# Three-hop graph scores on eight cores: a carried set split into two halves at other units of a pass

### Which function is being tuned?

```python
all_emb = concatenate([user_emb, item_emb])          # 37,500 nodes x 64
acc = e = all_emb
for _ in range(3):                                   # 375,000 edges
    e = segment_sum(vals[:, None] * e[cols], rows, num_segments=37500)
    acc = acc + e
light_out = acc / 4
user_lm = 0.1 * ((phi3 @ phi4)[:, :1000] @ user_lm_T) + 0.9 * (phi2 @ user_lm_T)
gamma_id = sum(light_out[:12500][users] * light_out[12500:][items], axis=1)
gamma_lm = sum(user_lm[users] * item_lm[items], axis=1)
return 0.5 * gamma_id + gamma_lm
```

### What does the change do?

The set's work on VectorE is cut into two pairs of columns (`carry_pair`), done ahead of units 5 and 7 of each half body where the whole was done ahead of unit 3. TensorE spreads the columns behind unit 3 where it was unit 1, and sums the set in two halves (`sum_pair`) behind units 0 and 1 of the next half body, where it summed it whole behind unit 4. ScalarE copies the sums out, and stages the set that comes two sets later, ahead of its units 5 and 13, where it was 3 and 11. The last set of each hop now runs over into the next body or behind the tail. In the hop of level 0, TensorE and ScalarE get a third body written out.

```diff
--- before.py
+++ after.py
@@ -694,11 +694,12 @@
 
             def next_set(hop, i):
 
-                level, pair, earlier_pair, next_pair = hop
-                if i == 3 and earlier_pair:
+                level, pair, earlier_pair, this_pair, next_pair = hop
+                if i == 5 and earlier_pair:
                     take_sums(1)
-                    stage(level, pair * (2 * SET) + SET, 1)
-                if i == 11:
+                    if this_pair:
+                        stage(level, pair * (2 * SET) + SET, 1)
+                if i == 13 and this_pair:
                     take_sums(0)
                     if next_pair:
                         stage(level, (pair + 1) * (2 * SET), 0)
@@ -759,18 +760,17 @@
                     take(act, s_pass["act"], 1)
                     take(act, s_low[0], 16 * HALF_SETS)
                     tell(0)
-                    alone = (0, PAIRS[0], 1)[level]
+                    alone = (0, PAIRS[0] + 1, 1)[level]
                     for k in range(alone):
                         for h in range(BUFFERS):
-                            make_steps(h, hop=(level - 1, k, k > 0, level == LAST or k < alone - 1))
-                    if level == 1:
-                        take_sums(1)
+                            make_steps(h, hop=(level - 1, k, k > 0, k < PAIRS[level - 1], k < PAIRS[level - 1] - 1))
                     with act.Fori(alone, BODIES) as k:
                         for h in range(BUFFERS):
-                            make_steps(h, hop=(1, k, True, True) if level == LAST else None)
+                            make_steps(h, hop=(1, k, True, True, True) if level == LAST else None)
                     for h in range(TAIL):
-                        make_steps(h, more=(h < TAIL - 1), hop=(1, BODIES, True, False) if level == LAST else None)
+                        make_steps(h, more=(h < TAIL - 1), hop=(1, BODIES, True, True, False) if level == LAST else None)
                     if level == LAST:
+                        take_sums(0)
                         take_sums(1)
                     if level:
                         beyond(level - 1)
@@ -801,24 +801,25 @@
                 take(pe, s_hop_bank, 1)
                 pe.matmul(cols_bank[:, 0:n * P], ones_f[:, :], diag[:, h, 0:n, :].rearrange("p j e -> p (j e)"), start=True, stop=True).then_inc(s_cols, 1)
 
-            def sum_cols(h, n=SET):
-
-                take(pe, s_sel[h], 1)
-                take(pe, s_source_here[h], 1)
-                for j in range(n):
-                    first = j // MERGED * MERGED
-                    merged = range(first, min(first + MERGED, n))
+            def sum_pair(h, first, n=SET):
+
+                merged = range(first, min(first + MERGED, n))
+                if first == 0:
+                    take(pe, s_sel[h], 1)
+                    take(pe, s_source_here[h], 1)
+                for j in merged:
                     for of in merged:
                         pe.matmul(sums_bank[:, j * GROUP:(j + 1) * GROUP], sel[:, of, (j - first) * P:(j - first + 1) * P], carried[:, h, of, :], start=(of == first), stop=(of == merged[-1]))
                     last = pe.matmul(out_bank[0:GROUP, 0:DIM], carried[:, h, j, :], source[:, h, j, :], start=False, stop=False, skip_group_check=True)
-                last.then_inc(s_summed[h], 1)
+                if merged[-1] == n - 1:
+                    last.then_inc(s_summed[h], 1)
 
             def beyond(level):
 
                 columns = pe.value_load(rounds_i[0:1, level, 1:2], min_val=1, max_val=W - IN_PASS[level])
                 with pe.Fori(0, columns) as k:
                     spread_cols(0, 1)
-                    sum_cols(0, 1)
+                    sum_pair(0, 0, 1)
 
             def words_of_low(i):
 
@@ -849,7 +850,7 @@
                                              start=(pair == 0), stop=last_pair, tile_position=(0, j * WORD_LANES))
                 last.then_inc(s_masked_used[pair % 2], 1)
 
-            def read_body(level, n, more, carries=False):
+            def read_body(level, n, more, carries=False, sums_before=False, sums_behind=False):
 
                 for i in range(n):
                     take(pe, s_masked[i % 4], 1)
@@ -859,12 +860,13 @@
                         pe.sem_inc(s_word_of_used[i // UNITS], 1)
                     if i % 2:
                         own_words(level, i // 2, i == n - 1)
-                    if carries and i % 8 == 1:
+                    if i % 8 < 2 and (carries if i >= 8 else sums_before):
+                        sum_pair(1 - i // 8, i % 8 * MERGED)
+                    if carries and i % 8 == 3:
                         spread_cols(i // 8)
-                    if carries and i % 8 == 4:
-                        sum_cols(i // 8)
-                if carries and n < BODY:
-                    sum_cols(1)
+                if sums_behind:
+                    for first in range(0, SET, MERGED):
+                        sum_pair(1, first)
 
             def last_sum(t):
 
@@ -928,12 +930,12 @@
                     take(pe, s_pass["pe"], 1)
                     for i in range(AHEAD):
                         words_of_low(i)
-                    alone = PAIRS[0] if level == 1 else 0
+                    alone = (0, PAIRS[0] + 1, 1)[level]
                     for k in range(alone):
-                        read_body(level, BODY, True, carries=True)
+                        read_body(level, BODY, True, carries=(k < PAIRS[level - 1]), sums_before=(k > 0))
                     with pe.Fori(alone, BODIES) as k:
-                        read_body(level, BODY, True, carries=(level == LAST))
-                    read_body(level, TAIL * UNITS, False, carries=(level == LAST))
+                        read_body(level, BODY, True, carries=(level == LAST), sums_before=(level == LAST))
+                    read_body(level, TAIL * UNITS, False, carries=(level == LAST), sums_before=(level == LAST), sums_behind=(level == LAST))
 
                     take(pe, s_near, 1)
                     if level == LAST:
@@ -1128,12 +1130,15 @@
             def read_body(level, n, before=None, more=True, carries=False):
 
                 for i in range(n):
-                    if carries and i % 8 == 3:
-                        carry(level - 1, i // 8)
+                    if carries and i % 8 in (5, 7):
+                        carry_pair(level - 1, i // 8, i % 8 - 5)
                     coming = (i + AHEAD) % BODY
                     if coming in VECTOR_UNITS and (more or i + AHEAD < n):
                         spread_low(coming)
                     mask_words(level, i, before)
+                if carries and n < BODY:
+                    for first in range(0, SET, MERGED):
+                        carry_pair(level - 1, 1, first)
 
 
             dve.wait_ge(s_lm_pe, 4)
@@ -1173,38 +1178,42 @@
                     last = dve.tensor_scalar(mark_hi[:, b, j, :], iota[:, :], src_hi[:, b, j:j + 1], None, ALU.is_equal)
                 last.then_inc(s_mark[b], 1)
 
-            def carry(level, h, n=SET):
-
-                take(dve, s_cols, 1)
-                dve.tensor_tensor(to_trash[:, h, 0:n], trash_of[:, 0:n], c4[:, h, 0:n], ALU.subtract)
-                for j in range(n):
-                    first = j // MERGED * MERGED
+            def carry_pair(level, h, first, n=SET):
+
+                merged = range(first, min(first + MERGED, n))
+                spot = slice(first, merged[-1] + 1)
+                of_pair = slice(first * P, (merged[-1] + 1) * P)
+                if first == 0:
+                    take(dve, s_cols, 1)
+                    dve.tensor_tensor(to_trash[:, h, 0:n], trash_of[:, 0:n], c4[:, h, 0:n], ALU.subtract)
+                for j in merged:
                     until = (j - first + 1) * P
                     last = dve.scalar_tensor_tensor(sel[:, j, 0:until], cols_bank[:, first * P:first * P + until], c4[:, h, j:j + 1], before_set[:, MERGED * P - until:],
                                                     ALU.is_equal, ALU.mult, accum_out=earlier[:, h, j:j + 1])
                 settle(last)
 
-                settle(dve.scalar_tensor_tensor(moved[:, h, 0:n], earlier[:, h, 0:n], 0.0, to_trash[:, h, 0:n], ALU.is_gt, ALU.mult))
-                take(dve, s_dst_used[h], 1)
-                dve.tensor_tensor(dst[:, h, 0:n], moved[:, h, 0:n], c4[:, h, 0:n], ALU.add).then_inc(s_dst[h], 1)
-
-                for j in range(n):
-                    first = j // MERGED * MERGED
-                    until = min(first + MERGED, n) * P
-                    dve.tensor_scalar(sel[:, j, 0:until - first * P], cols_bank[:, first * P:until], c4[:, h, j:j + 1], None, ALU.is_equal)
+                if merged[-1] == n - 1:
+                    settle(dve.scalar_tensor_tensor(moved[:, h, 0:n], earlier[:, h, 0:n], 0.0, to_trash[:, h, 0:n], ALU.is_gt, ALU.mult))
+                    take(dve, s_dst_used[h], 1)
```

(16 more changed lines are left out.)

### What does the profiler show before the change?

The page is one execution under the profiler, slowest core; times in us unless marked ns, Lnnn a source line. Parts: engine busy times, 40 slices in busy tenths (PEclk is TensorE's granted clock), DMA queues, the critical chain, the costliest instruction groups (busy, mean ns, idle before and its releaser), DMA issues. The chain is left out here.

```text
span 1986.4 us, 21757 instructions; the slowest of 8 cores (1806.7 to 1986.4 us)
## 1 busy us (share of the span) xinstructions
PE 591.3 (30%) x6706; PEld 247.2 (12%) x6706; DVE 896.6 (45%) x1402; ACT 578.2 (29%) x797; POOL 949.5 (48%) x901
## 2 busy tenths in 40 slices
PE   0246651466631156766610111011111111111111
PEld 0201110122100012222210000000000001000000
DVE  5548897367988446666687105972000000000000
ACT  3147760356840045555400111011111111111111
POOL 1000005143016436665621667886666666676664
PEclk9987785567875567676755555555555555555555
DMA  7399950978920286675320110001111111111111
GB/s 218 134 252 274 291 140 1 238 183 210 280 69 1 42 185 142 136 142 131 77 69 6 24 24 17 16 21 23 23 25 24 20 24 22 24 24 21 24 24 16
DMA packets 68643, 179.98 MB, mean 91 GB/s; under 512 B 32381, under 2 KB 32381, under 8 KB 58093
## 3 DMA queue, kind: packets, MB, share of 16 engines
q1 hardware_dynamic: 33149, 149.54, 28.5%
q0 software_dynamic: 35296, 28.24, 8.7%
q10 hardware_dynamic: 144, 1.57, 0.2%
HBM read 149.08 MB, written 30.18 MB: 90 GB/s over the span
## 5 line engine op out<-in xcount | busy, mean ns | idle before, releaser
L718 ACT ACTIVATE work<-lists,step_bias 128x2048 f16<-128x2048 uint8 x207 | 400.6, 1992 | 221.3 <-ACTq L399 167.7
L1120 DVE SCALAR_TENSOR_TENSOR lists<-lists,digits,map_bank 128x1024 f32<-128x1024 uint8 x276 | 345.6, 1278 | 155.1 <-DVEq L399 148.4
L558 POOL DMA_INDIRECT work<-emb,last_idx x304 | 307.8, 1012 | 181.3 <-POOLq L399 92.5
L560 POOL DMA_INDIRECT work<-weights,last_idx x304 | 309.5, 1018 | 92.6 <-issue 78.9
L873 PE MATMUL bank<-work 128*64 128x64 f32 x608 | 101.2, 318 | 795.8 <-issue 554.0
L686 ACT ACTIVATE work<-work,last_cvr 128x64 f32<-128x64 f32 x304 | 89.1, 340 | 742.7 <-ACTq L399 400.6
L835 PE MATMUL map_bank<-work,step_map 64*32 64x512 f16 x3312 | 174.4, 500 | 250.1 <-PEq L399 179.9
L513 POOL DMA_INDIRECT weights<-work,dst x66 | 118.8, 1800 | 266.1 <-POOLq L399 220.9
L1438 DVE TENSOR_TENSOR light<-light,bank 64x256 f32<-64x256 f32 x1 | 0.4, 411 | 543.8 <-DVEq L399 543.8
L548 POOL DMA_INDIRECT found<-edge_records,at_i x72 | 79.0, 1097 | 337.0 <-POOLq L399 317.8
L873 PEld LDWEIGHTS bank<-work 128*64 128x64 f32 x608 | 77.1, 214 | 820.1 <-issue 820.0
(11 more groups left out here) (254 smaller groups left out, 772.4 us busy)
## 6 DMA issues: line engine op xcount, KB each, us to landing
lists<-row_low_digits SPq DMA_DIRECT2D x138, 512.0 KB
lists<-row_words SPq DMA_DIRECT2D x276, 128.0 KB
weights<-zeros SPq DMA_DIRECT2D x36, 512.0 KB, 12.4
work<-emb,last_idx POOLq DMA_INDIRECT x304
work<-weights,last_idx POOLq DMA_INDIRECT x304
edge_records<-lists SPq DMA_DIRECT2D x1, 4608.0 KB, 20.3
lists<-row_bits SPq DMA_DIRECT2D x3, 1536.0 KB, 11.5
lists<-vals SPq DMA_DIRECT2D x2, 1536.0 KB, 18.4
```

What stands on the lines that cost most here:

```text
L558: pool.indirect_dma_start(last_source[:, t, j, :], None, emb, bass.IndirectOffsetOnAxis(last_col(t, j), 0)).then_inc(s_last_got[t], 16)
L560: pool.indirect_dma_start(last_weight[:, t, j, :], None, weights[1], bass.IndirectOffsetOnAxis(last_row(t, j), 0)).then_inc(s_last_got[t], 16)
L718: act.activation(steps[:, b, :, :].rearrange("p r c -> p (r c)"), low[:, h, u * RUNS * RUN:(u + 1) * RUNS * RUN], ACT.Sign, bias=step_bias ...
L1120: dve.scalar_tensor_tensor(masked[level][:, i % 4, :], word_of[level][:, h, u * HALF_SETS * RUN:(u + 1) * HALF_SETS * RUN], digits[:, 0:1] ...
```

### What were the times without the change?

| what | value |
|---|---|
| time, median of 3 runs | 1977.87 us (1975.73 to 1996.77) |
| profiled execution: its time, and span of its slowest core | 1988.14 us, 1986.4 us |
| spans of the cores | 1806.7 to 1986.4 us |
| busy: VectorE, ScalarE, GpSimd, TensorE | 896.6, 578.2, 949.5, 591.3 us |
| masks of VectorE (L1120) in 500 to 550 us, level 1 behind its hops | 31 |
| masks of VectorE (L1120) in 850 to 900 us, level 2 with hops | 17 |
| granted clock, share of full speed, in those two stretches | 0.86, 0.74 |
| ScalarE step pattern (L718), mean | 1992 ns |

### What was predicted before the run?

No engine is full in passes with hops; an engine-changing chain between sums bounds them. About +2.9 us for each of 16 sets is 46 us, plus some 3, less a third for slack: 2009 us, range 1962 to 2034.

### What happened to the run time?

The kernel now needs 3.3% more time.

The changed kernel takes 2056.22 us (median of 4 executions, 2037.54 to 2077.67), the kernel before 1981.32 us (median of 4, 1975.73 to 1996.77). The ratio is 1.033, 95% interval 1.022 to 1.045: slower, and by more than the forecast 31 us (the medians are 75 us apart). A ratio that has an interval leaves out the executions in which one die was over 1% longer than the other at a lower clock, here the one of 2077.67 us; a ratio without an interval is that of the medians, since one side had no other executions.

The account below looks back on a forecast made before the run.

Parts of the forecast that it names:

- The mechanism: Passes with hops: ScalarE's step for unit 13 stands behind the sums' copy, TensorE wants it at unit 11; VectorE waits too.
- The total for a set: Passes with hops, 8 units: +4.6 + 0.9 + 0.3 - 2.9, about +2.9 us.
- the discount: A third taken off the summed loss for slack, above all GpSimd's gathers at each pass's start, which get two more units.
- 46 + 3 us: 46 us for 16 sets, 12 in level 2 and 4 in level 1, plus some 3 us for the final set.
- the chain: Engine-changing stretch between two sums in hop passes, 24.4 us per 8 units: TensorE's unit, masks, spreading, carry, masks, sums.
- the sets' price: Levels 1 and 2: about +2.9 us for each of 16 sets, 46 us together.
- the last set: End of the hop passes: the final set, now carried behind the tail, adds some 3 us.
- the wait: TensorE at unit 11 waits for ScalarE's step for unit 13, behind the copy of sums: 4.5 us more a set.
- the split: Second pair of sums stands behind one more own-words block (0.6 to 1.05 us); two carries need two handovers (0.3 us).
- masks that the halved sums would hide: VectorE masks during half sums, hiding one mask and one digit spread more (1.28 + 1.28 us) and about 0.3 us handover.
- The price of the halved carry: VectorE's carry in hop passes: two carries need two handovers, 0.3 us a set.
- The way to the other side: If TensorE doesn't wait for ScalarE's step, finer interleaving gains some 2 us a set: 1948 us; faster by over 1%: 0.17.

### Why the prediction had the direction and missed the size

The main cause of the loss is the place of ScalarE's copy of the sums, with the staging behind it. In the change they stand ahead of a step pattern that TensorE wants two units behind those sums, so both engines wait for sums, copy, staging and step in turn. With the copy and the staging two units later, and all else as changed, the pass of level 2 takes 268.7 us instead of 311.8 (kernel before: 274.4). With the copy and staging moved to such a place in the otherwise untouched kernel that pass takes 311.2 us, and the whole kernel 2.9% longer, against 3.3% for the full change.

- **The mechanism was right.** The prediction said that TensorE would wait for the step of unit 13 behind the copy, and VectorE then for the columns. TensorE idles 3.68 us there, and VectorE's wait for columns went from 1.3 to 6.0 us a set.
- **The total for a set was right, in part by luck: +2.9 us forecast, +3.1 measured** (37.4 us in 12 sets of level 2) and 3.7 in level 1 (14.8 us in 4 sets), on the die without late ends. Its terms were not (below).
- **The step that failed is the discount.** From 46 + 3 us the prediction took off a third, "for slack that the chain doesn't show, above all GpSimd's gathers at the start of each pass". No such slack was there: the two passes lost 52 us on the die without late ends, no less than the 46 of the chain. The discount is the largest part of the miss, and not all of it. The undiscounted sum would have given 2027 us; the measured 2056.22 lies above the range of 1962 to 2034. Of the 44 us between the forecast rise of 31 and the measured 75, the discount is 18 (from 49 to 31, a little over the third that it was said to be), the sets' price 6, the last set 5, and some 15 are more than the passes on the die without late ends show.
- **The last set was mis-sized.** Carried behind the tail, it costs 8.3 us (4.4 to 12.7, from the last mask to the AND behind the pass) where 3 were forecast: the wait for the columns (5.45 us) and both half carries all stand in front of the pass's end, with no mask between them.
- **The terms of the set's sum were partly wrong and cancelled.** Forecast for a set were 4.5 us for the wait (4.6 in the sum), 0.9 + 0.3 us for the split and 2.9 us back for masks that the halved sums would hide. Measured from kernel to kernel, in level 2: spreading, carry and sums at their later places, nothing split, -20 us (274.4 to 254.3); sums halved, -1; carry halved, +15 (253.3 to 268.7); copy and staging ahead of the step that TensorE wants two units behind the sums, +43 (268.7 to 311.8). So the wait cost 3.6 us a set and the halved sums hid nothing; the gain of 20 us comes from the later places, not from the halves. Which of these places gives it was not tried apart.
- **The price of the halved carry was put too low, and the clock was not in the sum.** The prediction gave two carries 0.3 us more for a set. Against the whole carry, the halved one costs 27 us in level 2 with the copy where the change has it, and 15 with the copy and staging two units later (2.3 and 1.3 us a set), while VectorE's work stays at 188 to 189 us. VectorE's waits ahead of its masks double in both cases, from 33 to 63 us; with the later copy a wait of 24 us for gathered rows goes at the same time, so less is lost. TensorE is busy longer with the same matmuls, 154 to 207 us with the later copy, as the granted clock goes from 0.77 to 0.57 (175 to 215 us and 0.69 to 0.56 with the copy where the change has it). It waits ahead of its map product 37 times where it was 27, and 47 times where it was 37. The Trainium skill, in TensorE: Matmul & The Clock Gate, What's actually happening, has it that "the default state is throttled, and activity releases the throttle". The trace agrees with that within these two pairs, where the kernel that waits more often has the lower clock, and not across kernels: the kernel before waits 47 times at 0.67, the change with the later copy 37 times at 0.57. So the clock goes with the loss in both pairs, but that it causes it, and why it falls, is not shown.
- **The way to the other side.** The prediction held that without TensorE's wait for the step the finer interleaving would gain some 2 us a set. With the copy and staging two units later, the carry whole and only the sums halved, level 2 takes 253.3 us where the kernel before takes 274.4, 1.8 us a set; but the reason was another, as with the sums whole too it takes 254.3.
- **What stays open.** The slowest core, on the die with late ends, lost 52.6 us in level 2 in its profile and not 37.4; its die as a whole lost 34.0 (median 310.3 to 344.3). The profiled execution was also the longest of the four. The slowest core's additional 15 us are thus not explained: how much of its loss is due to the late ends was not separated.

### What carries over to other kernels?

An instruction that waits for another engine blocks all that stands behind it in its own queue. So before placing it, count how many buffers ahead that queue has worked, and put the wait behind the last item that the other engine needs until it has delivered: moving one copy and its staging by two units of 16 was worth 43 us in a pass of 312. When a chain read from the rows gives a sum, don't shade it for slack that no row shows. And splitting a block to interleave it can have a price beyond its handovers: with VectorE's carry in halves the pass took 15 to 27 us longer, and TensorE, whose work wasn't split, ran it at a lower granted clock (0.57 for 0.77 and 0.56 for 0.69).

### What did the runs show of the hardware?

TensorE's matmuls can end much later than the profile draws them, on one die only. In the changed kernel, core 0:

```profile
858.12 1.06 PE L836 MATMUL map_bank<-work,bitmap 64*32 64x512 f16 x16
...
862.05 1.05 PE L836 MATMUL map_bank<-work,step_map 64*32 64x512 f16 x16 [2.87 <-PEq L399]
...
865.07 1.28 DVE L1122 SCALAR_TENSOR_TENSOR lists<-lists,digits,map_bank 128x1024 f32<-128x1024 uint8 x1 [3.47 <-DVEq L399]
...
868.49 0.63 PE L836 MATMUL map_bank<-work,step_map 64*32 64x512 f16 x2 [0.80 <-issue]
...
869.93 0.59 PE L836 MATMUL map_bank<-work,step_map 64*32 64x512 f16 x1 [0.81 <-issue]
```

The mask at 865.07 needs the group drawn as over at 859.2; the trace's semaphore record of that group is at 864.93, 5.75 us behind the drawn end, and that of the next is 6.91 us behind. In the kernel before 30 to 34 of the 92 such signals of level 2 came over 0.3 us late on each of cores 0 to 3 (88 to 153 us in all), and 0 or 1 on each of cores 4 to 7. On another chip it was cores 4 to 7, on a third cores 0 to 3. It shows in the passes with hops (in level 1 on few signals) and not in that of level 0, where the DMA engines are busiest (0.93 of the time on core 4 before, 0.66 in level 2). The records of the granted clock hold the same two levels on both dies. The cause was not tried. The Trainium skill, in Perfetto Trace Analysis, Tensor Engine Instruction, says that the profiler estimates a matmul's end from its size, and that this hopefully matches the real one; here it does on one die (within 0.01 to 0.1 us on nearly all signals) and doesn't on the other.
